# Three edits to a four-layer convolution and attention kernel: an earlier image load, two biases moved, half products paired

### What does this kernel compute?

```python
# layer 0
xf = x.reshape(b, c, n)                                   # 4 x 128 x 4096
g = einsum('oc,bcn->bon', Wg, xf) + bg[:, None]           # 64 rows
theta = einsum('oc,bcn->bon', Wt, xf) + bt[:, None]
phi = einsum('oc,bcn->bon', Wp, xf) + bp[:, None]
f = einsum('bcn,bcm->bnm', theta, phi)                    # 4096 x 4096
a = softmax(f, axis=-1)
y = einsum('bnm,bom->bon', a, g)
out = x + einsum('co,bon->bcn', Ww, y) + bw[:, None]
...
# layer 3
h = einsum('bchw,oc->bohw', x, w_in) + b_in[None, :, None, None]
f = rfft2(h in 8x8 patches) * fft_filter
h = irfft2(f)
...
```

### What does the change do?

- The load of image b+1 is queued before the store of image b. It still waits for the semaphore that says that the input buffer is free, which layer 2 raises.
- The bias of g and that of layer 3's first convolution no longer go through TensorE. VectorE adds them as it takes the results out of the banks. In layer 3 this takes over a copy that ScalarE made.
- The rests of theta and the heads of phi get a second copy on partitions 64 to 127 (QL, KH). Maxima tiles are computed in pairs: two products of 128 rows, and then the second products of both tiles, 64 rows each, one on rows 0 to 63 and one on rows 64 to 127 of TensorE's array. The two rows for the shift, zero for maxima, are left out there. A step has one pair (three steps have two) where it had two tiles, or three.
- In the first unit of an image the maxima tiles go through four banks where they had two. The loop over the three middle units is unrolled.

```diff
+            def load(b): ...      # waits xin_free, loads XIN
+            def spread_queries(b): ...
+            def store(b): ...     # waits for the last stage, stores X
+            load(0)
+            with sp.Fori(0, nb - 1) as b:
+                spread_queries(b)
+                load(b + 1)
+                store(b)
...
-            def l0_tile(t, col):
-                r, m = t // NCH, t % NCH
-                rows = bass.ds(col + r * BLK, BLK)
-                mm(PS[:, t % 2, :], QA[:, rows], KA[:, chunk(m)], start=True, stop=False)
-                return mm(PS[:, t % 2, :], QB[0:66, rows], KB[0:66, chunk(m)], start=False, stop=True)
+            def l0_tiles(ua, t, col, banks):
+                rows = slice(col + t // NCH * BLK, col + t // NCH * BLK + BLK)
+                first = t % banks
+                for i in range(2):
+                    if banks == 2 or t >= 2:
+                        pe.wait_ge(L0.tile_free, ua * TILES + (t + i + 3 - banks))
+                    mm(PS[:, first + i, :], QA[:, rows], KA[:, chunk((t + i) % NCH)], start=True, stop=False)
+                mm(PS[:, first, :], QB[0:64, rows], KB[0:64, chunk(t % NCH)],
+                   start=False, stop=True).then_inc(L0.tile_scored, 1)
+                mm(PS[:, first + 1, :], QL[64:128, rows], KH[64:128, chunk((t + 1) % NCH)],
+                   start=False, stop=True).then_inc(L0.tile_scored, 1)
...
-                    mm(o, XIN[:, j * BLK:(j + 1) * BLK], w("wg"), start=True, stop=False)
-                    last = mm(o, ONES[0:1, 0:BLK], w("bg", 1), start=False, stop=True)
+                    last = mm(o, XIN[:, j * BLK:(j + 1) * BLK], w("wg"), start=True, stop=True)
...
-                with pe.Fori(0, NCH // 2 - 1) as q:
+                for q in range(NCH // 2 - 1):
...
-                            mm(o, XP[:, g % 2, q * 128:(q + 1) * 128], w("w_in"), start=True, stop=False)
-                            last = mm(o, ONES[0:1, :], w("b_in", 1), start=False, stop=True)
+                            last = mm(o, XP[:, g % 2, q * 128:(q + 1) * 128], w("w_in"), start=True, stop=True)
...
# ScalarE, theta/phi stage
+                    go(KH[64:128, chunk(t)], PS[64:128, (2 * t + 1) % 4, :], ACT.Identity, bias=w("bp2")[64:128, :])
# ScalarE, layer 3
-                        go(HT[:, g % 2, :], PS[:, g % 2, :], ACT.Copy).then_inc(h3_copied, 1)
# VectorE
-                    v.tensor_reduce(MX[...], PS[:, t % 2, :], AX.X, ALU.max).then_inc(L.tile_free, 1)
+                    v.tensor_reduce(MX[...], PS[:, t % banks, :], AX.X, ALU.max).then_inc(L.tile_free, 1)
...
+                            v.scalar_tensor_tensor(QL[64:128, chunk(t)], PS[64:128, j % 4, :], w("bt2")[64:128, :],
+                                                   QA[64:128, chunk(t)], ALU.add, ALU.subtract).then_inc(p0_free, 1)
-                    v.tensor_copy(GT[...], PS[:, 4 + j, :]...)
+                    v.tensor_tensor(GT[...], PS[:, 4 + j, :]..., w("bg")... , ALU.add)
...
+                        tt(HT[:, n % 2, :]..., PS[:, n % 2, :]..., by_quarter(w("b_in")), ALU.add).then_inc(h3_copied, 1)
```

More of the change, by code:

```diff
@@ L79 @@
 TILE_PLAN = [3 if s % 5 == 2 else 2 for s in range(29)] + [0] * 3
+PAIR_PLAN = [2 if s in (7, 15, 23) else 1 for s in range(29)] + [0] * 3
 PIECES = 8
+assert sum(PAIR_PLAN) == 32
 assert sum(TILE_PLAN) == 64 and len(TILE_PLAN) == STEPS
@@ L120, in build @@
         QA, QB, KA, KB = (area(8 * i, 8, FP16) for i in range(4))
+        QL, KH = area(64, 8, FP16), area(72, 8, FP16)
         GT = area(32, 8).rearrange("p (j o) -> p j o", j=NBLK)
@@ L290, in _, with load @@
             sp.dma_start(K[:, :], consts).then_inc(loaded, 16)
-            with sp.Fori(0, nb) as b:
+            def load(b):
                 sp.wait_ge(xin_free, b + 1)
@@ L294, in _, with spread_queries @@
                 sp.dma_start(XIN[:, :], x[bass.ds(b, 1), :, :].rearrange("a p n -> (a p) n")).then_inc(x_loaded, 16)
+            def spread_queries(b):
                 for g in range(NCH // 2):
@@ L302, in _, with store @@
                             sp.dma_start(QS[h][at:at + 32, cols], STAGE[g % 2][rows, 0, part, :]).then_inc(p1_spread[g % 2], 16)
+            def store(b):
                 sp.wait_ge(stage_done, b * (4 * STAGES) + 4 * STAGES)
+                sp.sem_inc(wait_passed, 1)
                 sp.dma_start(out[bass.ds(b, 1), :, :].rearrange("a p n -> (a p) n"), X[:, :]).then_inc(out_stored, 16)
+            load(0)
[3 more added lines that the diff above has]
+                store(b)
+            spread_queries(nb - 1)
+            store(nb - 1)
             sp.wait_ge(out_stored, 16 * nb + 16)
@@ L402, in tiles @@
                     for _ in range(more):
-                        pe.wait_ge(L.tile_free, ua * TILES + (t + 1))
-                        a_tile(t, a_col).then_inc(L.tile_scored, 1)
-                        t += 1
+                        if L is L0:
+                            l0_tiles(ua, t, a_col, 4 if ub is None else 2)
+                            t += 2
+                        else:
+                            pe.wait_ge(L.tile_free, ua * TILES + (t + 1))
+                            a_tile(t, a_col).then_inc(L.tile_scored, 1)
+                            t += 1
                 for s in range(STEPS):
-                    planned = TILE_PLAN[s] if ua is not None else 0
+                    planned = (PAIR_PLAN if L is L0 else TILE_PLAN)[s] if ua is not None else 0
                     tiles(min(planned, 1))
@@ L446, in _ @@
                 stage_end(pe, b, pe_at)
-                a = dict(a_tile=l0_tile, a_scores=l0_scores)
+                a = dict(a_scores=l0_scores)
                 bb = dict(b_scores=l0_scores, b_sums=l0_sums)
@@ L990, in _ @@
                 stage_end(act, b, act_at)
[L991 to L995, removed]
-                        go(HT[:, g % 2, :], PS[:, g % 2, :], ACT.Copy).then_inc(h3_copied, 1)
[L997 to L1001, removed]
+                for i in range(NCH):
+                    act.wait_ge(i3_made, b * NCH + (i + 1))
+                    go(HP[:, 8 * i + 1:8 * i + 9, 1:SIDE + 1].rearrange("p r (q c) -> p r q c", q=4),
+                       PS[:, 4 + i % 2, :].rearrange("p (q r c) -> p r q c", q=4, r=8), ACT.Copy).then_inc(i3_placed, 1)
                 stage_end(act, b, act_at)
@@ L1091, in _, with maxima @@
             dve.wait_ge(loaded, 32)
-            def maxima(L, u, at, rows_to, between=None, odd_steps=None):
+            def maxima(L, u, at, rows_to, between=None, odd_steps=None, banks=2):
                 for t in range(64):
                     dve.wait_ge(L.tile_scored, u * TILES + (t + 1))
-                    v.tensor_reduce(MX[:, t // 8, t % 8:t % 8 + 1], PS[:, t % 2, :], AX.X, ALU.max).then_inc(L.tile_free, 1)
+                    v.tensor_reduce(MX[:, t // 8, t % 8:t % 8 + 1], PS[:, t % banks, :], AX.X, ALU.max).then_inc(L.tile_free, 1)
                     if odd_steps is not None and t in (1, 5):
@@ L1112, in maxima, with l0_maxima @@
                     v.tensor_copy(rows_to(i), PS[at:at + 2, i, :]).then_inc(L.tile_free, 1)
-            def l0_maxima(u, col, between=None):
-                maxima(L0, u, 64, lambda i: QB[64:66, bass.ds(col + i * CH, CH)], between)
+            def l0_maxima(u, col, between=None, banks=2):
+                maxima(L0, u, 64, lambda i: QB[64:66, bass.ds(col + i * CH, CH)], between, banks=banks)
             def l1_maxima(u, pair, col, between=None, odd_steps=None):
@@ L1165, in _ @@
                             v.scalar_tensor_tensor(QB[0:64, chunk(t)], PS[0:64, j % 4, :], w("bt2", 64), QA[0:64, chunk(t)],
-                                                   ALU.add, ALU.subtract).then_inc(p0_free, 1)
+                                                   ALU.add, ALU.subtract)
+                            v.scalar_tensor_tensor(QL[64:128, chunk(t)], PS[64:128, j % 4, :], w("bt2")[64:128, :],
+                                                   QA[64:128, chunk(t)], ALU.add, ALU.subtract).then_inc(p0_free, 1)
                         else:
@@ L1173, in _ @@
                     dve.wait_ge(g0_made, b * 4 + (j + 1))
-                    v.tensor_copy(GT[:, 8 * j:8 * j + 8, :], PS[:, 4 + j, :].rearrange("p (j o) -> p j o", o=IC))
+                    v.tensor_tensor(GT[:, 8 * j:8 * j + 8, :], PS[:, 4 + j, :].rearrange("p (j o) -> p j o", o=IC),
+                                    w("bg").rearrange("p (one o) -> p one o", one=1).to_broadcast([128, 8, IC]), ALU.add)
                 stage_end(dve, b, dve_at)
                 u0 = b * (NCH // 2)
-                l0_maxima(u0, 0)
+                l0_maxima(u0, 0, banks=4)
                 l0_maxima(u0 + 1, 2 * CH)
@@ L1585, in _, with by_quarter @@
                 dve.wait_ge(filt_placed, b + 1)
[L1586 to L1591, removed]
+                def by_quarter(row):
+                    return row.rearrange("p (one c) -> p one c", one=1).to_broadcast([128, 4, 128])
+                for n in range(NCH + 1):
```

(17 more changed lines are left out.)

### What did one profiled run look like?

How to read it: one execution, slowest core, us unless ns; L and a number is a source line. 1 busy time by engine, 2 the same in 40 slices (tenths; PEclk the granted TensorE clock), 3 DMA queues, 4 the chain that set the end, 5 groups by cost and what they waited for, 6 DMA issues and landing times.

```text
span 10952.7 us, 138876 instructions
## 1 busy us (share of the span) xinstructions
PE 8064.1 (74%) x35464; PEld 2500.1 (23%) x35464; DVE 7020.9 (64%) x12024; ACT 4947.2 (45%) x6300; POOL 3396.8 (31%) x1535
## 2 busy tenths in 40 slices
PE   9989995337988999533798899953379889995336
PEld 3222221003322222100332222210033222221003
DVE  4367775884536777588453677758845367775884
ACT  2335554762233555476223355547522335554752
POOL 4634451000363445100036344510003634441000
PEclk8989997667798999766779899976677989997667
DMA  0010000000001000000000100000000010000000
GB/s 22 0 24 1 1 1 0 1 1 0 16 0 24 1 1 1 0 0 1 0 16 0 24 1 1 1 0 1 0 4 13 0 24 1 1 1 0 1 1 8
DMA packets 20484, 53.85 MB, mean 5 GB/s; under 512 B 6304, under 2 KB 6304, under 8 KB 18592
## 3 DMA queue, kind: packets, MB, share of 16 engines
q1 hardware_dynamic: 10656, 33.21, 1.0%
q10 hardware_dynamic: 9216, 12.60, 0.5%
HBM read 12.23 MB, written 8.39 MB: 2 GB/s over the span
## 4 chain that ended last, share of the span: by engine, by line
PE 58%; DVE 16%; issue 14%; ACT 4%; POOL 3%; DVEq 2%; ACTq 1%; DMA 1%; POOLq 0%; SPq 0%; PEldq 0%
PE PS L335 18%; PE PS L356 9%; PE PS L364 6%; DVE SM L1097 5%; PE PS L320 3%; POOL ARENA L1032 3%; PE PS L321 3%; ACT XIN L898 2%; PE PS L327 2%; PE PS L328 2%; PE PS L416 1%; DVE XIN L1363 1%; PE PS L736 1%; PE PS L669 1%; DVE ARENA L1370 1%
## 5 line engine op out<-in xcount | busy, mean ns | idle before, releaser
L1097 DVE TENSOR_REDUCE SM<-PS 128x1 f32<-128x512 f32 x5120 | 3399.7, 688 | 1580.1 <-PE PS L356 968.0
L761 ACT ACTIVATE ARENA<-PS 128x1024 f32<-128x1024 f32 x2560 | 2617.2, 1024 | 3257.1 <-PE PS L364 1957.7
L1056 POOL TENSOR_TENSOR ARENA<-ARENA 128x1024 f32<-128x1024 f32 x896 | 2113.7, 2359 | 2392.9 <-ACT ARENA L761 1850.8
L356 PE MATMUL PS<-ARENA 96*128 96x512 f16 x4096 | 1611.7, 405 | 331.4 <-DVE SM L1097 249.7
L335 PE MATMUL PS<-ARENA 128*32 128x512 f32 (+1 forms) x10240 | 1665.7, 616 | 67.4 <-ACT ARENA L761 61.3
L1032 POOL TENSOR_TENSOR ARENA<-ARENA 128x1024 f32<-128x1024 f32 x480 | 1128.8, 2352 | 1047.9 <-ACT ARENA L761 1024.3
L898 ACT ACTIVATE XIN<-ARENA 128x1024 f16<-128x1024 f32 x1056 | 1197.3, 1137 | 481.1 <-DVE ARENA L1375 403.5
L364 PE MATMUL PS<-ARENA 98*128 (+1 forms) x4096 | 1248.4, 387 | 7.2 <-DVE ARENA L1112 3.5
L1071 POOL COPY ARENA<-X 128x512 f32<-128x512 f32 x32 | 19.5, 615 | 3460.6 <-DVEq L282 3327.7
L356 PEld LDWEIGHTS PS<-ARENA 96*128 (+1 forms) x4096 | 376.5, 97 | 2175.4 <-issue 1798.2
L335 PE MATMUL PS<-ARENA,SM 128*32 128x512 f32 (+1 forms) x4736 | 646.2, 604 | 15.0 <-POOL ARENA L1032 15.0
(11 more groups left out here) (266 smaller groups left out, 8145.4 us busy)
## 6 DMA issues: line engine op xcount, KB each, us to landing
ARENA<-XIN SPq DMA_DIRECT2D x192, 64.0 KB, 2.1
ARENA<-XIN ACTq DMA_DIRECT2D x192, 64.0 KB, 2.1
XIN<-x_dram SPq DMA_DIRECT2D x4, 2048.0 KB, 12.8
out_dram<-X SPq DMA_DIRECT2D x4, 2048.0 KB, 8.2
W<-weights_dram SPq DMA_DIRECT2D x1, 2211.5 KB, 8.4
K<-consts_dram SPq DMA_DIRECT2D x1, 1536.0 KB, 11.6
```

The source lines that it names most:

```text
L356: return mm(PS[:, t % 2, :], QS[h][0:96, bass.ds(col + r * BLK, BLK)], KS[h][0:96, chunk(m)], start=True, stop=True)
L761: go(P[s % 4].rearrange("p (i n) -> p i n", i=2), PS[:, 2 + 2 * (s % 2):4 + 2 * (s % 2), :], ACT.Exp, scale=scale).then_inc(L.p_ready, 1)
L1056: nc.gpsimd.tensor_tensor(PSUMS[j % 3], P[2 * j % 4], P[(2 * j + 1) % 4], ALU.add).then_inc(L1.p_summed, 1)
L1097: v.tensor_reduce(MX[:, t // 8, t % 8:t % 8 + 1], PS[:, t % 2, :], AX.X, ALU.max).then_inc(L.tile_free, 1)
```

### What were the times without the change?

| what | before |
|---|---|
| median of three runs | 10952.1 us (10947.43 to 10961.89) |
| the profiled execution | 10954.38 us, span 10952.7 us |
| busy: TensorE (PE), VectorE (DVE), ScalarE (ACT), GpSimd (POOL) | 74%, 64%, 45%, 31% |
| chain that ended last, by engine | PE 58%, DVE 16%, issue 14%, ACT 4%, POOL 3% |
| one ScalarE copy in the theta/phi stage (L804, L806, L807: 32 each) | 683, 685, 679 ns |
| one VectorE step in that stage (L1165, L1168: 32 each) | 743, 757 ns |
| POOL in the stretch 3000 to 3075 us (middle of an attention) | busy 53.77 of 75 us, PE 74.03, granted clock 1.00 |

### What was expected?

TensorE was taken to set the end where the change acts. Terms of -38, -71, +23, -44, -65, +14 and -64 us were summed to -245 us, giving 10705 us, range 10635 to 10800 us.

### What happened to the run time?

The kernel now needs 2.6% less time.

The changed kernel takes 10666.7 us (median of four runs, 10648.19 to 10673.21), against 10954.4 us for the kernel before on the same chip: a ratio of 0.9735, with a 95% interval of 0.9718 to 0.9751, or 288 us less. The first fence has lines of the page of the changed kernel: its span, and the shares of the chain that ended last by engine.

A forecast was written before the change was run, and what follows sets the result against it.

The forecast's parts named there:

- the bias products: Bias products off TensorE: products for g -17.7 us an image, -71 us; layer 3 -14 to -19 us an image, -64 us.
- half products side by side in the middle units: Middle units: two half products running at once save about 0.17 us for each of 384 pairs, -65 us.
- steps with two pairs: Middle units: the three steps with two pairs wait for the second bank, about 0.4 us each, +14 us.
- The first unit's gain: Each image's first unit: three products for two tiles and four banks make VectorE the limit, -11 us an image, -44 us.
- The load: Between images: the load, alone on the chain for 12.30 us, hides behind layer 2 for three of four images, -38 us.
- ScalarE's fourth copy: Theta/phi at image start: four copies a chunk, not three, 21.9 us against TensorE's 16.22 us; +5.6 us an image, +23 us.
- The slower rival: Middle units: pairs want both banks free, each step one reduction (0.69 us) longer, +265 against -194 us, 11023 us; slower: chance 0.03.

### Why was the prediction right or wrong?

The time of 10666.7 us lies within the range, 10635 to 10800 us, and 38 us under the 10705 us that were forecast. That is luck in part: a step that failed, and an earlier load whose gain was taken too high, are made up for by steps whose gain was taken too low. (The sum itself is a little off: three times 12.30 us are 37 us and not 38, 32 products of 0.41 us are 13 us and not 14, and 245 us off 10952.1 us leave 10707 us.)

**The main cause: the bias products left TensorE.** With them alone put back as one-row products the kernel took 10906.6 us, so 240 us of the 288 us hang on them; 202 us of these stand in the two stages that held the products, and 38 us in layers that no edit touched, for which no cause was found. The prediction took them at their own time, 64 us in layer 3 and 48 us, net, at the images' starts. Measured were 28.1 us an image in layer 3 (54.9 to 26.8 us), 112 us in all, and 19.1 us an image at the start (52.6 to 33.5 us), 76 us. Two costs were missing. A one-row product between products of 128 rows leaves its own weight load in the open and that of the next: each product then came 0.42 us behind the last, and with bias products of 128 rows 0.22 us. And TensorE stood at the lower clock. Before the change it was busy without a gap in layer 3 at a granted clock of 0.50 (busy time of PE, PEld, DVE, ACT and POOL, then the clock):

```profile
5373.00:5389.00 16.00, 16.00 (x43) 10.48 (x42) 4.53 (x3) 1.20 (x2) 1.41 (x3) 0.50 0.00 1
```

It reached the full clock 24.7 us into that stage; after the change it did so 4 us into it. An estimate from the chain: at the full clock a chunk took 5.08 us before (5399.16 to 5404.24 us) and 2.64 us after (2609.51 to 2612.15 us), and eight times the difference is 19.5 us; most of the other 8.6 of the 28.1 us go with the late clock. With bias products of 128 rows the kernel took 10719.7 us and the clock rose as early; with one-row products in groups, so that one row and 128 rows seldom took turns, 10802.2 us, and the clock still stayed at 0.50 for 18 us. So open loads and the lower clock were both part of what the change removed. Why the clock stays low beside one-row products was not found out.

**The step that failed: half products side by side in the middle units.** The prediction gave each of 384 pairs 0.17 us, less 14 us for steps with two pairs, and so 51 us. The units from the first shift products on took 376.4 us, against 376.2 us before. The two half products do start together, both at 2886.08 us, and a step still takes 2.85 us where it took 2.86 us, because the way from 128-row to 64-row products and the way back each leave a load of 0.10 us in the open: the product after the change came 0.32 us behind the last, where 0.22 us was usual. With the second products one behind the other, of 66 rows each and with no load in the open, the kernel took 10660.4 us, the same time; with one 66-row product in place of the two, the step fell to 2.64 us and the kernel to 10596.4 us, so TensorE was the limit there and nothing else ate the gain. The wait in the steps with two pairs was priced about right at 0.4 us: such a step and the next take 7.03 us together, two others 5.70 us, and of the 1.33 us between them the products of the further pair are 0.86 us (2885.54 to 2886.40 us), which leaves 0.47 us (an estimate).

**The first unit's gain** was taken too low, and its mechanism was half of what happened: 11 us an image were forecast, 18.4 us measured (60.0 to 41.6 us). The limit did move from TensorE to VectorE. But the prediction took about 0.7 us for a reduction, from a single one's 0.69 us; two back to back take 1.19 us, so 0.60 us each. And by its own figure for the lower clock, 1.73 us for two tiles' four products, three products would take 1.30 us; at that clock a pair took 1.50 us, more than the reductions' 1.19 us. VectorE became the limit because the granted clock rose to 1.00 about 5 us into the unit, where before it was 0.50 all through (2806 to 2866 us), and the prediction had no such term. By an estimate from these rows, 32 pairs at 1.50 us would have taken 10 us more than at 1.19 us. With two banks instead of four the clock stayed at 0.50, the unit took 82.2 us and the kernel 10844.9 us.

**The load** was right in its mechanism, and its gain was taken too high: 38 us were forecast. The gap went from 13.6 to 4.7 us, 27 us over three images. What remains, 4.7 us from the stage's end to the first product in which the chain shows two stretches without a visible wait (2.87 and 1.46 us), had been hidden behind the load's 12.30 us.

**ScalarE's fourth copy** came out about as forecast: the products for g begin 20.4 us after the first product of theta (2681.06 to 2701.42 us), where theta and phi took 16.2 us before, +4.1 us an image against the 5.6 us forecast. With the bias products put back as they were, the way from theta's first product to the first maxima product took 57.3 us against 52.6 us before the change, 4.7 us more. What the prediction did not see is that the products for g, now 7.25 us long, leave VectorE's memsets and last additions as the end of the stage.

The slower rival, that each pair in the middle units waits for one reduction more, did not come about: the steps with one pair were no longer. Something like it shows between the two pairs of a double step, and with two banks in the first unit, where products and reductions took turns at 2.53 us a pair.

### What carries over to other kernels?

Price a small product by what it does to its neighbours: one of 64 rows or of one row among products of 128 left a weight load in the open on the way in and on the way out, here 0.1 us each in float16 (0.32 us to the next product in place of 0.22 us) and about 0.2 us each in float32 (0.42 us in place of 0.22 us), and in the attention these were as long as the product saved (a step of 2.85 us for one of 2.86 us); 66 rows among 128 cost nothing there (0.22 us). A bias belonged here in the instruction that empties the bank, where VectorE had room for it (in layer 3 of the changed kernel busy 14.81 of the 26 us from 2600 to 2626 us): 10666.7 us, against 10719.7 us with products of 128 rows of a constant and 10906.6 us with products of one row of ones. Look at the granted clock of the very stage, as a product that leaves a stage at the lower clock can return more than its own time: those of layer 3, priced at 64 us, returned 112 us.

### What did the runs show of the hardware that was not expected?

- TensorE was busy without a gap for 16 us and more at a granted clock of 0.50, with one-row products between the others (2625 to 2641 us in the run with these put back); with 128-row products in their place the clock was 1.00 from 4 us into the stage (2607 to 2623 us in that run).
- A one-row product of 128 columns in float32, between products of 128 rows, made each product come 0.42 us behind the last; four in a row cost 1.08 us, and four of 128 rows 0.89 us (at 2642.92 and 2642.03 us in the run with the products in groups).
- VectorE's reductions of 128x512 from a bank take 0.69 us alone and 0.60 us each in pairs (1.19 us from pair to pair).
- In float16 with 512 columns, going from 128 rows to 64, or back, cost 0.10 us each (0.32 us to the next product, where 0.22 us was usual); going from 128 to 66 rows and back cost nothing (0.22 to 0.23 us).
